# Eight experts summed in PSUM behind a masked input, with a new order of three engines over the last three sublayers

**Profiler page.** One profiled execution on the slowest core, in us unless ns is written; L12 is line 12 of the kernel. 1 busy time (PEld: TensorE's weight loads), 2 busy tenths in 40 slices (PEclk: granted clock), 3 DMA queues, 4 the chain that ended last, 5 costly groups with the idle time before them and its releaser, 6 DMA issues.

```text
span 547.1 us, 7398 instructions
## 1 busy us (share of the span) xinstructions
PE 381.8 (70%) x2495; PEld 291.1 (53%) x2495; DVE 382.9 (70%) x1547; ACT 167.1 (31%) x327; POOL 45.6 (8%) x67
## 2 busy tenths in 40 slices
PE   2764878797896536655330179999999993588596
PEld 2542546464465413334320169889898972255474
DVE  2787837778124389999679745678897799978630
ACT  2251253351611512223130224356454531022021
POOL 2046000000001000000000002500100000000100
PEclk9855859577578755567675569999999998569895
DMA  5150000000054240000200000000000000000000
GB/s 130 34 167 0 1 1 2 0 2 1 0 184 126 84 135 2 2 1 15 57 9 5 0 0 2 1 1 0 2 2 0 2 1 0 1 0 1 10 10 20
DMA packets 14382, 13.84 MB, mean 25 GB/s; under 512 B 2626, under 2 KB 11144, under 8 KB 14088
## 3 DMA queue, kind: packets, MB, share of 16 engines
q1 hardware_dynamic: 13504, 12.83, 8.1%
q10 hardware_dynamic: 840, 0.53, 0.5%
HBM read 10.07 MB, written 2.16 MB: 22 GB/s over the span
## 4 chain that ended last, share of the span: by engine, by line
PE 47%; DVE 37%; DMA 6%; ACT 5%; issue 3%; ACTq 1%; POOL 1%; SPq 0%; DVEq 0%; POOLq 0%
PE PS L809 11%; PE PS L821 11%; DVE Z L1295 4%; DVE Z L1452 4%; DVE Z L1446 3%; ACT big L1047 3%; PE PS L563 3%; DVE Z L1444 3%; PE PS L629 2%; DMA Dw<-dD 2%; DVE acc L1741 2%; PE PS L903 2%; DVE y L1244 2%; PE PS L914 2%; DMA dD<-Dun 2%
## 5 line engine op out<-in xcount | busy, mean ns | idle before, releaser
L1179 ACT ACTIVATE Z<-PS,b1c 128x256 f32<-128x256 f32 x128 | 53.6, 470 | 52.0 <-PE PS L809 51.2
L809 PE MATMUL PS<-yT,big 128*128 128x256 f32 x256 | 63.4, 392 | 1.9 <-ACT yT L979 1.9
L821 PE MATMUL PS<-big,Z 128*128 128x128 f32 x512 | 62.6, 276 | 0.0
L821 PEld LDWEIGHTS PS<-big,Z 128*128 128x128 f32 x512 | 61.2, 192 | 1.6
L809 PEld LDWEIGHTS PS<-yT,big 128*128 128x128 f32 x256 | 47.8, 197 | 8.7 <-ACT yT L979 3.0
L1295 DVE TENSOR_REDUCE Z<-PS 128x4 f32<-128x1024 f32 x32 | 37.9, 1218 | 6.1 <-PE PS L529 5.8
L1250 DVE SCALAR_TENSOR_TENSOR x<-PS,gate,x 128x256 f32<-128x256 f32 x20 | 9.6, 481 | 45.9 <-PE PS L595 24.7
L979 ACT ACTIVATE Z<-PS 128x512 fp32r<-128x512 f32 (+3 forms) x36 | 18.5, 525 | 74.2 <-PE PS L536 40.7
L439 POOL TENSOR_TENSOR rstd<-veps,halfc 128x2 f32<-128x2 f32 x16 | 11.2, 699 | 312.6 <-DVE veps L1236 312.6
L1452 DVE TENSOR_TENSOR_SCAN Z<-Z,Dw 128x17 f32<-128x17 f32 x158 | 30.6, 194 | 8.9 <-DMA Dw<-dD 8.9
L1444 DVE TENSOR_TENSOR Z<-Z 128x16 f32<-128x16 f32 x158 | 27.8, 176 | 5.4
(11 more groups left out here) (301 smaller groups left out, 783.4 us busy)
## 6 DMA issues: line engine op xcount, KB each, us to landing
big<-in_L_ffn_W SPq DMA_DIRECT2D x1, 2048.0 KB
dD<-Dun SPq DMA_DIRECT2D x1, 1071.0 KB, 6.7
Dw<-dD SPq DMA_DIRECT2D x1, 1071.0 KB
dD<-Dun SPq DMA_DIRECT2D x1, 527.0 KB, 2.7
x<-in_x SPq DMA_DIRECT2D x1, 512.0 KB, 4.2
cx<-in_ctx SPq DMA_DIRECT2D x1, 512.0 KB, 5.5
ads<-in_L_ffn_W SPq DMA_DIRECT2D x8, 64.0 KB
We<-in_L_ffn_We SPq DMA_DIRECT2D x1, 512.0 KB
```

Of the source, the lines that this page charges most:

```text
L809: mm = pe.matmul(PS[:, 2 + 2 * (n % 2) + c // 2, (c % 2) * S:(c % 2 + 1) * S], w1[:, e, c * P:(c + 1) * P], yT[:, b, :], start=True, stop= ...
L821: mm = pe.matmul(PS[:, 6 + n % 2, t * D:(t + 1) * D], hT[:, CH * (n % 2) + c, t * P:(t + 1) * P], w2[:, e, c, :], start=(c == 0), stop=(c ...
L1179: last = act.activation(hT[:, CH * (n % 2) + c, :], PS[:, 2 + 2 * (n % 2) + c // 2, (c % 2) * S:(c % 2 + 1) * S], ACT.Relu, bias=b1c[:, e ...
```

**Starting point.**

| | before |
|---|---|
| time, median of 3 runs | 554.48 us (553.84 to 555.41) |
| time of the profiled execution | 548.91 us |
| its span | 547.1 us |
| TensorE matmul busy | 381.8 us (70%) |
| TensorE weight load busy | 291.1 us (53%) |
| VectorE busy | 382.9 us (70%) |
| ScalarE busy | 167.1 us (31%) |
| GpSimd busy | 45.6 us (8%) |
| chain that ended last, by engine | PE 47%, DVE 37%, DMA 6%, ACT 5% |

**Task.**

```python
def _L2_ffn_ref(x, Wr, br, We, be):                                  # sublayer 5
    logits = jnp.einsum('btc,ec->bte', x, Wr) + br
    gates = jax.nn.softmax(logits, axis=-1)
    mask = (gates > 0.5).astype(x.dtype)
    h = jnp.einsum('btc,edc->bted', x, We) + be                      # 8 experts, 128 -> 128
    return jnp.einsum('bted,bte->btd', h, mask)
...
x = x + jnp.tanh(g_xattn[2]) * _L2_xattn_ref(_layernorm(x), ctx, ctx)          # sublayer 4: attention over heads
x = x + jnp.tanh(g_ffn[2]) * _L2_ffn_ref(_layernorm(x), Wr, br, We, be)        # sublayer 5
x = x + jnp.tanh(g_xattn[3]) * _L3_xattn_ref(_layernorm(x), ctx, ctx, Wq, Wk, Wv)  # 6: retention, ((q k^T) * decay) v
x = x + jnp.tanh(g_ffn[3]) * _L3_ffn_ref(_layernorm(x), w1, b1, w2, b2)        # 7: 128 -> 512, gelu, 512 -> 128
```

**Modification.** Instead of eight products that are masked and added afterwards, the input is masked before the product, so that PSUM can add up the experts. For two experts at a time, TensorE multiplies the gates (one column broadcast over 128, in bf16) by the identity, which writes each row's gate to all partitions (`gate_rows`). VectorE multiplies the transposed input by that (`masked`, 512 elements wide, three buffers). TensorE adds the products of the masked input to the running sum of the batch in PSUM (`mixed`), and the biases come last (`bias`). VectorE then needs one addition per batch (`mix_add`). The gate test is `2 * exp > sum` in one instruction, without a reciprocal. The bias copies on ScalarE go away. The batches finish in the order 0, 1, 2, 3, and the programs of TensorE, ScalarE and VectorE over sublayers 5 to 7 are put in a new order. In the three long lists of calls below the old lines are left out (they stand in the kernel above).

```diff
-LAST = (0, 1, 3, 2)
+LAST = (0, 1, 2, 3)
...
+        yTm = part(16 * S, 3, 2, S)
...
-        gms = sb("gms", [P, B, T, E2])
+        gms = sb("gms", [P, B, T, E2], BF16)
...
-                    mm = pe.transpose(PS[0:E2, bank, at_ + t * P:at_ + (t + 1) * P], gms[:, b, t, :], ident[:])
+                    mm = pe.transpose(PS[0:E2, bank, :].bitcast(BF16)[:, 2 * at_ + t * P:2 * at_ + (t + 1) * P],
+                                      gms[:, b, t, :], identb[:])
...
+            def gate_rows(b, u):
+                n = 4 * POS[b] + u
+                pe.wait_ge(s["gm_s"], b + 1)
+                if n >= 2:
+                    pe.wait_ge(s["ym_s"], n - 1)
+                for h in range(2):
+                    for t in range(T):
+                        mm = pe.matmul(PS[:, 2 + n % 2, h * S + t * P:h * S + (t + 1) * P],
+                                       gms[:, b, t, 2 * u + h:2 * u + h + 1].broadcast_to([P, P]), identb[:],
+                                       start=True, stop=True)
+                mm.then_inc(s["rw_p"], 1)
+            def mixed(b, u):
+                n = 4 * POS[b] + u
+                pe.wait_ge(s["ym_s"], n + 1)
+                if POS[b] and u == 0:
+                    pe.wait_ge(s["x5"], POS[b])
+                for h in range(2):
+                    for t in range(T):
+                        c = t * D
+                        mm = pe.matmul(PS[:, 1, c:c + D], yTm[:, n % 3, h, t * P:(t + 1) * P], WeT[:, 2 * u + h, :],
+                                       start=(u == 0 and h == 0 and t == 0), stop=False)
+                mm.then_inc(s["mx_p"], 1)
             def bias(b):
-                n = POS[b]
                 pe.wait_ge(s["gmT_s"], b + 1)
-                if n:
-                    pe.wait_ge(s["eb_s"], n)
-                else:
-                    pe.wait_ge(s["lg_s"], 2)
-                for t in range(T):
-                    mm = pe.matmul(PS[:, 1, t * D:(t + 1) * D], gmT[:, b, t * P:(t + 1) * P], ber[:], start=True, stop=True)
+                for t in range(T):
+                    c = t * D
+                    mm = pe.matmul(PS[:, 1, c:c + D], gmT[:, b, t * P:(t + 1) * P], ber[:], start=False, stop=(t == T - 1))
                 mm.then_inc(s["eb_p"], 1)
-            def expert(b, *ks):
-                for k in ks:
-                    h, t = divmod(k, 2)
-                    n = 4 * POS[b] + k
-                    if n >= 3:
-                        pe.wait_ge(s["e2_s"], (n - 3) // 2 + 1)
-                    pe.matmul(PS[:, EXP[n % 3], :], yT[:, b, t * P:(t + 1) * P],
-                              WeT[:, 4 * h:4 * h + 4, :].rearrange("p e d -> p (e d)"), start=True, stop=True
-                              ).then_inc(s["e2_p"], 1)
...
             pe.wait_ge(s["mm1_s"], 2 * E1 * B)
+            pe.wait_ge(s["lg_s"], 2)
+            gate_rows(0, 0)
+            gate_rows(0, 1)
+            turn_gates(1, 0, 0)
+            gate_rows(0, 2)
+            mixed(0, 0)
+            mixed(0, 1)
+            gate_rows(0, 3)
+            gate_rows(1, 0)
+            mixed(0, 2)
+            gate_rows(1, 1)
+            mixed(0, 3)
             bias(0)
...
             pe.wait_ge(s["gmT_s"], 2)
             ln_T(5, 2)
+            gate_rows(1, 2)
+            mixed(1, 0)
+            logits(2, 0)
+            turn_gates(2, 0, 0)
+            mixed(1, 1)
+            mixed(1, 2)
+            gate_rows(1, 3)
+            gate_rows(2, 0)
+            mixed(1, 3)
+            gate_rows(2, 1)
             bias(1)
...
+            gate_rows(2, 2)
+            mixed(2, 0)
             pe.wait_ge(s["gmT_s"], 3)
             ln_T(5, 3)
...
+            mixed(2, 1)
+            logits(3, 0)
+            gate_rows(2, 3)
+            mixed(2, 2)
+            mixed(2, 3)
+            ln_T(6, 0)
+            gate_rows(3, 0)
+            bias(2)
+            queries(0)
+            mixed(3, 0)
+            gate_rows(3, 1)
+            turn_gates(3, 0, 0)
+            gate_rows(3, 2)
+            retentions(0)
+            mixed(3, 1)
+            gate_rows(3, 3)
+            ln_T(6, 1)
             retained(0)
...
+            queries(1)
+            mixed(3, 2)
+            mixed(3, 3)
             bias(3)
...
+            pe.wait_ge(s["x6"], 1)
+            ln_T(6, 2)
+            retentions(1)
+            queries(2)
             pe.wait_ge(s["mm2_s"], E1 * B)
             ln_T(7, 0)
...
+            retained(1)
+            retentions(2)
+            pe.wait_ge(s["x6"], 2)
+            ln_T(6, 3)
             hidden(0)
...
+            retained(2)
             queries(3)
             narrowed(0)
...
             retentions(3)
...
             pe.wait_ge(s["x7"], 1)
             ln_T(7, 1)
...
+            pe.wait_ge(s["x5"], B)
+            ln_T(7, 2)
+            retained(3)
             hidden(1)
...
+            hidden(2)
             pe.wait_ge(s["x5"], B)
             ln_T(7, 3)
+            narrowed(1)
             hidden(3)
...
+            narrowed(2)
             narrowed(3)
...
...
-            def biased(b):
-                n = POS[b]
-                act.wait_ge(s["eb_p"], n + 1)
-                if n >= 2:
-                    act.wait_ge(s["e2_s"], 2 * n - 3)
-                copy(ebs[:, n % 2, :], PS[:, 1, 0:S]).then_inc(s["eb_s"], 1)
+                copy(gmT[:, b, :], PS[0:E2, bank, :].bitcast(BF16)[:, 2 * at_:2 * at_ + S]).then_inc(s["gmT_s"], 1)
...
             gate_exp(1)
...
+            gates_T(1, 0, 0)
+            head_exp(B - 1)
             ln_yT(5, 2)
...
             gate_exp(2)
...
+            gates_T(2, 0, 0)
             ln_yT(5, 3)
             gate_exp(3)
...
             act.activation(warm[:, 0:1], ones[:, 0:1], ACT.Gelu)
+            ln_yT(6, 0)
+            gates_T(3, 0, 0)
             ln_yT(6, 1)
+            ln_yT(6, 2)
             ln_yT(7, 0)
...
+            ln_yT(6, 3)
             gelus(0)
...
             ln_yT(7, 1)
...
+            ln_yT(7, 2)
             gelus(1)
+            gelus(2)
             ln_yT(7, 3)
             gelus(3)
...
...
-                own(v.reciprocal(lsm[:], lsm[:]))
-                own.settle()
-                own(v.tensor_tensor(lg, lg, lsm[:].unsqueeze(2).broadcast_to([P, T, E2]), ALU.mult))
-                own.settle()
-                v.tensor_scalar(gms[:, b], lg, 0.5, None, ALU.is_gt).then_inc(s["gm_s"], 1)
+                v.scalar_tensor_tensor(out=gms[:, b], in0=lg, scalar=2.0, in1=lsm[:].unsqueeze(2).broadcast_to([P, T, E2]),
+                                       op0=ALU.mult, op1=ALU.is_gt).then_inc(s["gm_s"], 1)
...
-            def mix(b, h):
-                ab = acc[:, 0]
-                n = POS[b]
-                v.wait_ge(s["gm_s"], b + 1)
-                v.wait_ge(s["eb_s"], n + 1)
-                v.wait_ge(s["e2_p"], 4 * n + 2 * h + 2)
-                for e in range(4):
-                    for t in range(T):
-                        own.settle(1)
-                        own(v.scalar_tensor_tensor(out=ab[:, t, :],
-                                                   in0=PS[:, EXP[(4 * n + 2 * h + t) % 3], e * D:(e + 1) * D],
-                                                   scalar=gms[:, b, t, 4 * h + e:4 * h + e + 1],
-                                                   in1=ab[:, t, :] if h or e else ebs[:, n % 2, t * D:(t + 1) * D],
-                                                   op0=ALU.mult, op1=ALU.add))
-                own.settle()
-                v.sem_inc(s["e2_s"], 1)
-                if h:
-                    add(5, b, ab.rearrange("p t d -> p (t d)"), 6)
+            def masked(b, u):
+                n = 4 * POS[b] + u
+                v.wait_ge(s["rw_p"], n + 1)
+                if n >= 3:
+                    v.wait_ge(s["mx_p"], n - 2)
+                v.tensor_tensor(yTm[:, n % 3], yT[:, b, :].unsqueeze(1).broadcast_to([P, 2, S]),
+                                PS[:, 2 + n % 2, :].rearrange("p (h s) -> p h s", h=2), ALU.mult).then_inc(s["ym_s"], 1)
+            def mix_add(b):
+                v.wait_ge(s["eb_p"], POS[b] + 1)
+                add(5, b, PS[:, 1, 0:S], 6)
...
...
+            stats((4, last))
             gates_open(1)
...
+            masked(0, 0)
             norm(4, last)
+            masked(0, 1)
+            v.wait_ge(s["ln_y"], nth(4, last))
+            head_scores(last, 0)
+            masked(0, 2)
+            head_scores(last, 1)
+            masked(0, 3)
+            head_scores(last, 2)
+            mix_add(0)
+            head_scores(last, 3)
+            stats((5, 2))
+            head_shift(last)
             norm(5, 2)
...
+            masked(1, 0)
             head_weights(last)
...
             head_values(last, 0)
+            gate_shift(2, 0)
             head_values(last, 1)
...
             gates_open(2)
             head_values(last, 2)
+            masked(1, 1)
+            masked(1, 2)
             head_values(last, 3)
+            masked(1, 3)
             head_add(last)
             stats((5, 3))
```

(192 more changed lines are left out.)

**Effect.** Run time went down by 3.6%.

The kernel after takes 530.74 us (median of 4 runs, 529.69 to 531.74). Beside it the kernel before took 554.16 us (median of 4, 546.61 to 555.41). The ratio, taken from the fast executions of both kernels and so not the quotient of these two medians (0.958), is 0.9642, with an interval of 0.9596 to 0.9688. Set on the 554.48 us that the prediction started from, it gives 534.6 us, a gain of 19.8 us where 13 were forecast. The profiled execution took 530.12 us, with a span of 528.3 us.

A forecast was written before the change was run, and what follows sets the result against it. VectorE was taken to bound the kernel mostly until the last layer-5 result, then TensorE the tail. That result 12 to 15 us earlier, less part kept by the tail, gave net about 13 us: 541 us, range 533 to 551.

The forecast's parts named there:

- Until the last layer-5 result it is mostly VectorE that sets the pace: From about 448 us to near 512 us, VectorE mostly paces; eight half-batch sums take 17.3 us and TensorE waits for them.
- 6 us less for the sums, most of about 3 us of waits, and about 1 us for the gates and the bias copies: Alternating stretch: 16 masked multiplications cost 11 us at most; expert-product waits mostly go; shorter gate arithmetic, no ScalarE bias copies.
- Smaller pieces interleave: Alternating stretch: smaller pieces with three buffers interleave with attention work, so waits of about 3 us should mostly go.
- TensorE's added work falls into its idle time: Mixing about 16 us against 18.9 us now, spreading at most 12 us, probably half; most falls into TensorE's present idle time.
- The tail is as long or slightly longer: After the last layer-5 result: interleaved layer-7 work is pushed behind it, so TensorE's tail keeps part of the gain.
- The rival, TensorE at its lower clock in the alternating stretch: Products take twice as long; mixing and spreading put 15 us or more on the path, about 558 us; chance of slower 0.08.

**Why the prediction was right, and where its sum was off.**

The main cause of the gain is VectorE's shorter sum together with an order of the engines that does not turn the saved time into waits. Up to the last layer-5 result VectorE was busy for 53.6 of 63.3 us before, and for 43.8 of 49.9 us after. With the new sum put into the old order, VectorE was also busy for only 45.6 us, but it waited for TensorE instead (20.1 us not busy), and the kernel was not faster (ratio 1.0038). With the new order and the old sum the ratio was 0.9947. Only both together gave 0.9642.

- **"Until the last layer-5 result it is mostly VectorE that sets the pace": right for the kernel before.** Of the chain of work that ended last, 39.1 us of that stretch lay on VectorE and 20.4 us on TensorE. After the change it is 20.8 and 27.1 us: the two pass the work to and fro. VectorE still has little time to spare, for doing each masked multiplication twice lengthened the stretch by 6.9 us for 9.4 us of added work.
- **"6 us less for the sums, most of about 3 us of waits, and about 1 us for the gates and the bias copies": right in size.** The 64 gated additions were busy for 17.6 us, the 16 masked multiplications for 10.6 us. VectorE's time not busy fell from 9.7 to 6.1 us. With the new sum in the old order VectorE was 8.0 us less busy, 1.0 us more than the sums account for. But these terms add up to 10 us, and the last layer-5 result was forecast 12 to 15 us earlier; the other 2 to 5 us had no term. The stretch got 13.4 us shorter, and the missing term is there in the trace: 2.5 us of VectorE's work moved behind the last layer-5 result.
- **"Smaller pieces interleave": right, but treated as given.** This was the condition for everything else. A masked batch goes from TensorE (spreading) to VectorE (mask), back to TensorE (products) and back to VectorE (addition). With the masks mostly in pairs in the old order, and the addition one or two steps behind them, VectorE waited 7.2 us for the ends of the sums, against 1.0 us in the kernel after, and another 5.1 us for retained products ahead of the last addition, and the stretch took 65.7 us. In the new order with the masks mostly single, but batch 3 still ahead of batch 2, those waits were 2.7 us and nothing, and the stretch 56.4 us; the order 0, 1, 2, 3 brought the remaining 6.5 us. It gives VectorE the masks of batch 2, whose gates are open, while batch 3 is still on its way to its gates. Whether another placement in the old batch order would do as well was not tried.
- **"TensorE's added work falls into its idle time": right for the spreading, with the mixing mis-sized.** Doing the spreading of the gates twice lengthened the stretch by 0.9 us and the time by 1.3 us (2.3 us by the ratios). The spreading was busy for 6.8 us where about 6 were estimated. The mixing products were busy for 20.9 us where 16 were estimated: at the higher clock eight took 1.94 us, as priced, but part of them ran at the lower clock. TensorE was all the same less busy up to the last layer-5 result (36.5 us, 42.2 before), since work of it too moved behind that point.
- **"The tail is as long or slightly longer": wrong, and it is the step that made the sum too small.** The tail went from 32.9 to 27.8 us, although TensorE does four batches of sublayer 7 in it, and not three. It was priced by its amount of work, and the clock was left out. But in the tail before, TensorE waited 2.94, 2.84, 0.47, 1.09, 0.47 and 0.93 us between its pieces, and its granted clock was 0.76, that is, for part of the time at the lower of its two levels (1.2 and 2.4 GHz): four narrowing products (eight records) that take 1.16 us took 2.07. After the change four batches stand close together, TensorE is busy for 26.7 of 27.8 us, and the clock is 1.00. Filling the waits of the kernel before with 31 products that nothing reads raised the clock in its tail to 1.00 and shortened the tail by 5.7 us, to 27.2 us, with its order left alone. So a higher clock alone can make a difference as large as the 5.0 us; how much of them it made in the kernel after, which has more work in the tail and fewer waits, no run separates. And 32.9 us is one execution: with the new sum in the old order nearly the same tail program took 29.8 us at a clock of 0.89, with the same last waits.
- **The rival, TensorE at its lower clock in the alternating stretch: it happened in part.** Between 460 and 480 us the clock was 0.57 (0.51 before the change), and eight mixing products on the chain of work took 3.78 us. On that chain 24 mixing products up to 480 us took 9.8 us, where 1.94 us per eight would make 5.8; by this estimate the lower clock put about 4 us on the path, and not the 15 us or more of the rival. Over the whole stretch the clock stayed the same (0.78 before, 0.79 after).

The Trainium skill, in "TensorE: Matmul & The Clock Gate" under "What's actually happening", says that "the default state is throttled, and activity releases the throttle". The traces agree: in the tail of the kernel before the clock was 0.76, and with the added products in its waits 1.00.

**What to carry to other kernels.**

When work is moved from the engine that sets the pace to another one and back, look for other work to cover each return, for without it the saving turned into waits here: put the pieces singly between other steps, and choose the order of the batches so that something ready stands where the next batch is still waiting. Price both parts in one kernel: tried apart, one gave nothing here and the other 3 us. And do not price a TensorE tail by its work at one clock: here a tail with waits of 0.5 to 3 us between its pieces ran at 0.76, and with the waits filled it ran at 1.00 and was 5.7 us shorter. Count, too, what only moves across the point at which a stretch is cut: 2.5 us of the 13.4 here.

**What the runs showed of the hardware.**

In the tail of the kernel before, TensorE waited 2.94 and 2.84 us ahead of its first slow pieces, and 1.09, 0.47 and 0.93 us around the last ones; over the last 18 us its clock was 0.66. Added products that no one reads made the tail faster; 31 of them shortened it by 5.7 us. But waits do not settle the clock by themselves: with the new sum in the old order the last waits were the same (1.09, 0.47 and 0.93 us), and the products behind them ran at the higher clock (four hidden products in 1.99 us, against 3.01 in the kernel before). What decided between the two is not shown.

The same program had different clocks in the same stretch: up to the last layer-5 result it was 0.78 in one execution of the old program and 0.74 in the filled one, which differs only later, and the stretch took 63.3 and 65.7 us. The times of the kernel before spread over more than 8 us in this study (546 to 555 us), the four runs of the kernel after, with a clock of 1.00 in its tail, over 2 us. That the clock makes this difference was not tried.

A product of 128 columns in bf16 takes 0.055 us at the higher clock (four in 0.22 us on the chain of waits after); one in 32 bits takes 0.24 us in the mixing (eight in 1.94 us). The Trainium skill, in "TensorE: Matmul & The Clock Gate" under "Wait — 56ns, not 53.3ns?", gives 55.6 ns from one start to the next for 128 columns once the clock is at its higher level. The trace agrees: 0.055 us for each of the bf16 products.
